# The first SiLU of a chunk ahead of the routing exponent, and the routing weights one expert later

## Time and profile before

| | before |
|---|---|
| time, median of 3 (us) | 1756.06 |
| lowest and highest (us) | 1754.45, 1761.74 |
| the profiled execution (us) | 1752.75 |
| its span in the profile (us) | 1749.7 |
| busy PE, DVE, ACT, POOL (share of the span) | 84%, 65%, 40%, 25% |
| L680, the product HH: count, busy us | 72, 88.2 |
| L728, the SiLU: count, busy us | 72, 72.9 |

### The profile page before, as it was taken

One profiled execution on the slowest core, in us unless ns is written; L12 is line 12 of the kernel. 1 busy time (PEld: TensorE's weight loads), 2 busy tenths in 40 slices (PEclk: granted clock), 3 DMA queues, 4 the chain that ended last, 5 costly groups with the idle time before them and its releaser, 6 DMA issues. The chain is left out here.

```text
span 1749.7 us, 36330 instructions
## 1 busy us (share of the span) xinstructions
PE 1463.4 (84%) x13008; PEld 882.3 (50%) x13008; DVE 1136.4 (65%) x2662; ACT 697.8 (40%) x942; POOL 433.5 (25%) x733
## 2 busy tenths in 40 slices
PE   5786899999999576749999998999985885497797
PEld 3443466666666333313443433444425782397697
DVE  3898455555554478858786876787826765564467
ACT  2221222222222043464565665566572441614414
POOL 1454000000000133341322322322222432606402
PEclk8898799999999888967998999999997896698899
DMA  3100000000000033341111111111003215511203
GB/s 113 44 1 0 1 0 0 0 0 0 0 0 1 14 96 114 126 92 24 33 26 20 33 26 20 30 28 20 2 2 128 91 37 139 113 52 51 50 3 51
DMA packets 91944, 69.24 MB, mean 40 GB/s; under 512 B 50080, under 2 KB 72480, under 8 KB 91552
## 3 DMA queue, kind: packets, MB, share of 16 engines
q1 hardware_dynamic: 90992, 66.75, 15.7%
q10 hardware_dynamic: 816, 0.59, 0.1%
HBM read 43.79 MB, written 23.13 MB: 38 GB/s over the span
## 5 line engine op out<-in xcount | busy, mean ns | idle before, releaser
L1151 DVE TENSOR_REDUCE MP<-PS 128x1 f32<-128x512 f32 (+3 forms) x768 | 383.1, 550 | 117.8 <-PE PS L1293 80.1
L1269 ACT ACTIVATE PT<-PS 128x1024 f32<-128x1024 f32 (+3 forms) x384 | 290.8, 811 | 164.8 <-PE PS L1339 164.1
L1289 PE MATMUL PS<-KS,QS 96*128 96x512 bf16 (+3 forms) x768 | 242.0, 349 | 27.1 <-DMA KS<-qk_parts 21.9
L1339 PE MATMUL PS<-QS,KS 99*128 99x512 bf16 (+3 forms) x768 | 193.0, 336 | 12.9 <-issue 7.9
L1234 POOL TENSOR_SCALAR_AFFINE_SELECT PT<-PT 128x256 f32<-128x256 f32 x256 | 102.0, 406 | 371.7 <-ACT PT L1269 370.0
L680 DVE TENSOR_TENSOR HH<-PS,SG 128x1024 f32<-128x1024 f32 x72 | 88.2, 1225 | 146.6 <-PE PS L774 135.7
L728 ACT ACTIVATE SG<-PS 128x1024 f32<-128x1024 f32 x72 | 72.9, 1023 | 254.8 <-PE PS L768 254.8
L1289 PEld LDWEIGHTS PS<-KS,QS 96*128 96x128 bf16 x768 | 71.5, 99 | 204.1 <-DVE MP L1151 110.1
L1316 PE MATMUL PS<-PT,VG 128*32 128x512 f32 (+3 forms) x1536 | 165.5, 503 | 5.8 <-POOL PT L1234 5.2
L757 PEld LDWEIGHTS PS<-WD,HH 128*128 128x128 f32 x1152 | 138.7, 192 | 30.6 <-issue 30.6
L774 PE MATMUL PS<-HT,WU 128*128 128x512 f32 x288 | 137.3, 599 | 10.7 <-DVE HH L680 10.7
(11 more groups left out here) (286 smaller groups left out, 2434.2 us busy)
## 6 DMA issues: line engine op xcount, KB each, us to landing
future_v<-VF SPq DMA_DIRECT2D x8, 1024.0 KB, 4.4
VF<-future_v SPq DMA_DIRECT2D x8, 1024.0 KB, 6.0
qk_parts<-PARTS SPq DMA_DIRECT2D x24, 256.0 KB, 2.6
QS<-qk_parts SPq DMA_DIRECT2D x96, 64.0 KB
KS<-qk_parts SPq DMA_DIRECT2D x96, 64.0 KB
XR<-ht_mid SPq DMA_DIRECT2D x8, 512.0 KB, 18.8
h<-H SPq DMA_DIRECT2D x8, 256.0 KB, 2.4
H<-h SPq DMA_DIRECT2D x8, 256.0 KB, 2.9
```

The source lines that it names most:

```text
L1151: nc.vector.reduce_max(c.MP[:, t, half, h:h + 1], c.PS[:, max_bank(u), 0:w], X_AXIS).then_inc(max_taken, 1)
L1269: nc.scalar.activation(c.PT[:, u % 2, p, :, 0:w], c.PS[:, 2 * p:2 * p + 2, 0:w], ACT.Exp).then_inc(exp_done, 1)
L1289: last = nc.tensor.matmul(c.PS[:, bank, 0:w], c.QS[0:KM, slot, h, t * P:(t + 1) * P], c.KS[0:KM, slot, h, 512 * half:512 * half + w], star ...
L1339: mm = nc.tensor.matmul(c.PS[:, h, 0:w], c.KS[0:KA, g, h, s * P:(s + 1) * P], c.QS[0:KA, g, h, first:first + w], start=True, stop=True)
```

```diff
@@ -679,7 +679,7 @@
                     dve.wait_ge(up_mm, done(i, NE, e))
                     nc.vector.tensor_tensor(c.HH[:, e % 2, :, :], c.PS[:, 4:6, :], c.SG[:, e % 2, :, :],
                                             ALU.mult).then_inc(mul_done, 1)
-                    if e == 0:
+                    if e == 1:
                         weights()
                     if e >= 1:
                         accumulate(e - 1)
@@ -718,8 +718,6 @@
                                                 scale=c.MCOL[:, 0, SCALE_B, b:b + 1],
                                                 bias=c.MCOL[:, 0, SHIFT_B, b:b + 1])
                 last.then_inc(h_ready, 1)
-                act.wait_ge(shifted, done(i))
-                nc.scalar.activation(c.EX[:, :, :], c.EX[:, :, :], ACT.Exp).then_inc(exp_done, 1)
                 for e in range(NE):
                     act.wait_ge(gate_mm, done(i, NE, e))
                     k = 2 * (e % 2)
@@ -727,6 +725,9 @@
                         act.wait_ge(mul_done, done(i, NE, e - 2))
                     nc.scalar.activation(c.SG[:, e % 2, :, :], c.PS[:, k:k + 2, :], ACT.Silu
                                          ).then_inc(silu_done, 1)
+                    if e == 0:
+                        act.wait_ge(shifted, done(i))
+                        nc.scalar.activation(c.EX[:, :, :], c.EX[:, :, :], ACT.Exp).then_inc(exp_done, 1)
```

## The result

| | before | with the change |
|---|---|---|
| time, median of 10 (us) | 1753.18 | 1743.55 |
| lowest and highest (us) | 1746.61, 1761.74 | 1737.98, 1747.53 |
| the profiled execution (us) | 1752.75 | 1744.02 |
| its span (us) | 1749.7 | 1742.0 |
| ACT busy (us) | 697.8 | 719.3 |

The ratio is 0.9946 with a 95% interval of 0.9923 to 0.9969: 9.5 us faster, with 5.4 to 13.5 us inside the interval. So the change is clear of noise, but whether it is worth more than half a per cent is not. The 1753.18 us are all ten executions of the kernel before; the first three of them gave 1756.06 us.

What follows compares the result with a forecast made beforehand. TensorE was taken to set the pace in the experts stage, waiting only at the second up-projection. Removing 7 waits of 1.50 us gives 1756.06 minus 10.5, 1745.6 us, range 1741 to 1751.

Steps and rivals of the forecast that it cites:

- The first SiLU: Chunk start on ACT: runs from 440.4 to 441.4 us instead of starting at 443.01, if its table is in place.
- HH: First product on DVE: starts when DVE is free, near 442.5 us instead of 444.07, and ends near 443.75.
- The second up projection: TensorE resumes there at about 443.85 us instead of 445.35, 1.50 us earlier, in seven chunks.
- ACT's exponent and loads: Behind the first SiLU: load, exponent, load take 441.4 to about 444.2 us; second SiLU ends near 445.3.
- The weights: Routing weights on DVE, behind the second product: end at about 447.9 us, off TensorE's path.
- The number of loads: Table loads on ACT: one more load, three in a chunk.
- The sum: Experts stage: 7 times 1.50 us, a gain of 10.5 us; the first chunk gains nothing.
- The way to slower: Table loads delay first or second SiLU by 2 times 1.28 us in 8 chunks: 20 us, 1776 us; slower 0.03.

Runs made afterwards that it cites:

- Abs: The kernel before with the absolute value in place of the routing exponent, order unchanged: 1750.99 us against 1752.56, ratio 0.9992.

## Why the prediction was right

The main cause: on ScalarE (ACT) the first SiLU of a chunk (a block of 512 tokens) stood behind the routing exponent and the table load that follows it. In seven of the stage's eight chunks TensorE (PE) waited about 1.5 us for the product HH, which VectorE (DVE) makes from that SiLU, because only then are the two PSUM banks free for the second up projection. Moving the exponent behind the SiLU on ACT alone took 11.50 us out of the stage and the kernel from 1752.56 to 1740.14 us; moving DVE's routing weights alone took out nothing (1752.74 against 1752.56 us), and together with ACT's move they add nothing (11.49 us). With the order left as it was and SiLU put in the exponent's place, which removes the load between them, 9.94 us of the 11.5 came. So the table load is most of the wait; the rest is the wait for the shifted logits, with the exponent.

Point by point, in us from the start of a chunk's first gate projection (the sixth chunk's, 438.42 before and 431.44 with the change):

- The first SiLU was forecast at 2.0 to 3.0, with a load hidden behind HT's activations. It ran from 2.00 to 3.02, and the load was hidden: it ended 2.76 us before the SiLU started.
- HH was forecast to start when DVE is free, at about 4.1. It started at 4.01, directly behind DVE's routing work.
- The second up projection was forecast at 5.43 and came at 5.28. This term was mis-sized: 1.50 us a chunk, measured 1.64. The forecast took printed ends as limits: it let HH start behind the printed end of DVE's last routing row (4.09) and PE resume behind the printed end of the second gate projection (5.40). HH started at 4.01 and ended at 5.23, and PE resumed 0.05 us later. A row of four such matmuls prints 1.88 or 1.96 us, but where nothing waits the next row starts 1.71 us after it (433.24 to 434.95). With the change the spacing was 1.77 us, so about 0.06 us a chunk is left of the wait. For the same reason the wait of PE that the profile of the kernel before prints, 10.7 us, is less than the 11.5 us that came when it went.
- ACT's exponent and loads were forecast to end at about 5.8, and the second SiLU at 6.9, ahead of the second up projection's end. The second SiLU ended at 6.90 (437.32 plus 1.02, less 431.44).
- The weights were forecast to end at about 9.5, off PE's path. They ended at 9.46, and the next down projection did not wait.
- The number of loads was forecast as three in a chunk, one more than before; it was four, two more. The load for HT's activations, which write the modulated input ahead of the first SiLU, stayed as well. This step of the forecast was wrong. ACT's 20.5 us more of busy time cost nothing, as ACT idled 2.76 us before the first SiLU even so.
- The sum was forecast as 10.5 us. The stage gave 11.5, and the whole kernel 9.5 us with 5.4 to 13.5 in the interval. The forecast of 1745.6 us stands 2.0 us above the 1743.55 measured. It started from 1756.06 us, the median of three executions; from the median of ten, 1753.18, the same sum gives 1742.7, so the 10.5 us are near both what the stage and what the whole kernel gave, and the interval can't tell them apart.

The way to slower, loads that delay the first or second SiLU by 2.56 us, did not come: a load cost ACT only the time that it was busy, and it was issued ahead of the wait for the matmul, while ACT would idle (429.40 us, where the SiLU was released at 433.44). The Trainium skill, "ScalarE: Activation LUTs", section "What ACT_TABLE_LOAD costs", states about 1283 ns for a load and about 1380 ns for a drain, 2.66 us in all for every switch. The trace agrees with the load, 1283 ns, and not with the drain: the load's whole effect is 1.40 us, as the SiLU starts 1.54 us behind the exponent with a load between them and 0.14 us without. An estimate by the page's 2.66 us a switch puts the second SiLU 5.55 us (twice 2.66, and the exponent's 0.23) behind the end of the first, at 440.0 us, 1.3 us past the second up projection's end at 438.70; it started at 437.32.

The profiled executions differ by 7.7 us (1749.7 and 1742.0), less than their stage's gain. From the last down projections of the stage to the end of the span the kernel before took 1165.8 us (1749.7 minus 583.93) and the changed one 1170.0 us (1742.0 minus 572.02). That part has the same instructions in both. With ACT's half alone it took 1159.7 us, with DVE's half alone 1168.5 us, and with SiLU for the exponent 1164.9 us. It spreads over 10 us without regard to the order on ACT, nearly as much as the stage gained, so no single execution's span shows the gain. One piece of it, 1.8 us, can be named. Right behind the stage come two groups of eight matmuls; the windows over each group (first the kernel before, then the changed one; PE busy, then PE's weight loads, DVE, ACT, POOL, granted clock):

```profile
610.00:613.00 3.00, 1.99 (x8) 1.44 (x8) 0.91 (x2) 0.00 (x0) 0.00 (x0) 1.00 0.00 0
```

```profile
598.00:603.00 5.00, 3.78 (x8) 2.52 (x8) 1.12 (x2) 0.00 (x0) 0.00 (x0) 0.62 0.00 0
```

The granted clock was back at 1.00, the 2.4 GHz level, for the second group of the kernel before, but 0.62, mostly the 1.2 GHz level, in the changed one. The first group ran at the lower level in both (0.59 and 0.50 over its window), behind an idle time of 17.4 and 17.3 us. Since the run with SiLU for the exponent also did its second group in 1.99 us, this is no effect of a shorter stage. But the run with ACT's half alone took 3.60 us for it, and those with DVE's half alone and with Abs 1.99 us; from one trace of each, an effect of the order on ACT can't be told from chance. Another piece stands in the up products of the last mixture of experts: 75.9 us from first to last weight load before and 78.7 with the change, but also 80.7 us with DVE's half alone. In these two PE was idle there for 3.4 and 6.7 us, and with Abs for 4.1 us, without anything that the profile shows as the reason; in the kernel before, with ACT's half alone and with SiLU for the exponent it was not. What moves this piece stays open.

## What to carry to other kernels

When two activation functions alternate on ACT and the large one feeds the engine that sets the pace, the small one goes behind it, even if that adds table loads, as long as they fit into ACT's idle time. Here 16 more loads in idle time cost no wait of PE, and the one load that stood between the data and its user cost 1.42 us in each of seven chunks. Read such a move from the first instruction that waits, and check what becomes the next release; here DVE's routing work took over within 0.06 us of no wait at all. Of a change with two halves, measure each alone: here the half that answered no wait in the profile, DVE's, was worth nothing alone and nothing beside the other.

## What the runs showed of the hardware

- A table load between two activations costs 1.40 us, 1.28 us of its own and 0.12 us for the overlap that two activations otherwise have (SiLU 0.14 us behind the start of a 0.23 us activation).
- Abs, used next to SiLU, still had a table load of 1.28 us behind it, and Identity too.
- A wait printed in front of a matmul is short by the time that a row of matmuls prints past the point where the next could start (1.88 us printed, 1.71 us to the next row): 1.53 to 1.54 us of wait printed, 1.64 us gained a chunk.
- A table load is issued ahead of the wait that its activation carries: the load at 429.40 us, the SiLU released at 433.44 us.
- Behind an idle time of PE of 17.4 and 17.3 us, the granted clock was back at 1.00 for the second group of eight matmuls in the kernel before (1.99 us) and only 0.62 in the changed one (3.78 us), a difference of 1.8 us.
